# First projections: one subtile's gathers ahead of a tile's scale, and half of the next turned input between the parts of q and k

**Trace summary.** The page is one execution under the profiler, slowest core; times in us unless marked ns, Lnnn a source line. Parts: engine busy times, 40 slices in busy tenths (PEclk is TensorE's granted clock), DMA queues, the critical chain, the costliest instruction groups (busy, mean ns, idle before and its releaser), DMA issues. The chain is left out here.

```text
span 2906.6 us, 49366 instructions
## 1 busy us (share of the span) xinstructions
PE 2476.0 (85%) x15174; PEld 1604.0 (55%) x15190; DVE 1960.2 (67%) x5524; ACT 1446.0 (50%) x3366; POOL 1095.6 (38%) x1556
## 2 busy tenths in 40 slices
PE   6785998677799999968777994899679999996998
PEld 5664997344433333347667993677553333334776
DVE  5564887665688878756665884665568887874444
ACT  3332554222358778733334552343456877874443
POOL 4653444766422223316563446662131222230000
PEclk9887999888889999989988996999788999998999
DMA  3434554544634545343435554331373454534000
GB/s 116 151 115 132 179 179 157 176 148 149 163 72 87 116 94 103 95 144 120 149 133 163 178 177 160 91 114 51 127 182 73 82 116 94 103 95 153 30 32 27
DMA packets 251508, 350.78 MB, mean 121 GB/s; under 512 B 42437, under 2 KB 200694, under 8 KB 245110
## 3 DMA queue, kind: packets, MB, share of 16 engines
q1 hardware_dynamic: 212854, 242.71, 32.0%
q0 software_dynamic: 38400, 104.91, 10.1%
HBM read 196.80 MB, written 149.92 MB: 119 GB/s over the span
## 5 line engine op out<-in xcount | busy, mean ns | idle before, releaser
L1299 DVE CUSTOM_DVE_ANT_0 attn_heads_masked_s<-attn_heads_s_ps,attn_heads_causal 128x768 bf16<-128x768 f32 (+7 forms) x1024 | 726.5, 754 | 145.7 <-PE attn_heads_s_ps L1101 130.8
L1218 ACT ACTIVATE attn_heads_probs<-attn_heads_st_ps 128x512 f32<-128x512 f32 (+3 forms) x1536 | 663.1, 494 | 238.2 <-PE attn_heads_st_ps L1120 224.4
L1136 PE MATMUL attn_heads_o_ps<-attn_heads_probs,attn_v_sb 128*32 128x512 f32 (+3 forms) x3072 | 330.4, 503 | 0.2
L1609 POOL DMA_INDIRECT xs_dram<-moe_route_xn,rows_at x256 | 257.2, 1005 | 180.1 <-DVE rows_at L1877 108.2
L1043 POOL TENSOR_SCALAR_AFFINE_SELECT attn_heads_probs<-attn_heads_probs 128x512 f32<-128x512 f32 x256 | 163.3, 638 | 370.0 <-ACT attn_heads_probs L1218 364.9
L1120 PE MATMUL attn_heads_st_ps<-attn_heads_more_st 99*128 99x512 bf16 x960 | 261.6, 329 | 0.1
L1101 PE MATMUL attn_heads_s_ps<-attn_heads_more_st 96*128 96x512 bf16 (+1 forms) x960 | 246.7, 335 | 13.4 <-DMA attn_heads_more_st<-k_dram 8.3
L2105 POOL DMA_DIRECT2D ys_dram<-moe_expert_y_sb x288 | 157.5, 547 | 244.2 <-DVE moe_expert_y_sb L2223 244.1
L1120 PEld LDWEIGHTS attn_heads_st_ps<-attn_heads_more_st 99*128 99x128 bf16 x960 | 84.5, 97 | 213.1 <-ACT attn_heads_probs L1218 157.9
L2137 PE MATMUL moe_expert_gu_ps<-moe_w_hi,moe_expert_xT_hi 128*128 x576 | 189.5, 329 | 1.4 <-DVE moe_expert_xT_lo L2205 1.4
L1101 PE MATMUL attn_heads_s_ps<-attn_stack 96*128 96x512 bf16 (+2 forms) x576 | 157.6, 358 | 26.3 <-DVE attn_heads_row_max L1299 11.3
(11 more groups left out here) (276 smaller groups left out, 6128.1 us busy)
## 6 DMA issues: line engine op xcount, KB each, us to landing
moe_expert_x_sb<-xs_dram SPq DMA_DIRECT2D x288, 128.0 KB, 2.1
ys_dram<-moe_expert_y_sb POOLq DMA_DIRECT2D x288, 128.0 KB, 2.1
o_dram<-attn_heads_oT SPq DMA_DIRECT2D x64, 256.0 KB, 6.0
moe_route_w_raw<-in_L_ffn_we_dram SPq DMA_DIRECT2D x96, 128.0 KB
q_dram<-attn_proj_parts SPq DMA_DIRECT2D x32, 384.0 KB, 2.8
k_dram<-attn_proj_parts SPq DMA_DIRECT2D x32, 384.0 KB, 2.8
x_mid<-moe_route_x_sb SPq DMA_DIRECT2D x16, 512.0 KB
attn_v_sb<-o_dram SPq DMA_DIRECT2D x32, 256.0 KB
```

What stands on the lines that cost most here:

```text
L1136: last = pe.matmul(o_ps[h * VW:(h + 1) * VW, use % OB, TILE - w:TILE], v_sb[:, at:at + VW], probs[:, G % NR, h, 0:w], start=(j == 0), stop ...
L1218: act.activation(probs[:, G % NR, h, 0:w], st_ps[:, v % NB, 0:w], ACT.Exp, scale=scale)\
L1299: dve.tensor_tensor_reduce(out=masked_s[:, use % 4, 0:w], in0=s_banks[:, at * TILE:at * TILE + w], in1=causal[:, SEQ - w:SEQ], scale=1.0, ...
L1609: pool.indirect_dma_start(xs_dram, bass.IndirectOffsetOnAxis(rows_at[:, n * SUB + s, k:k + 1], 0), xn[:, n % RX, s, :], None).then_inc(sca ...
```

**Starting point.**

| | before |
|---|---|
| median of 3 runs | 2897.75 us (2895.61 to 2902.35) |
| profiled execution, its own time | 2908.34 us |
| its span in the profile | 2906.6 us |
| PE, DVE, ACT, POOL busy in the span | 2476.0, 1960.2, 1446.0, 1095.6 us |
| 665 to 700 us (one tile of the stage): PE, DVE, ACT, POOL busy of 35 us | 25.25, 19.24, 11.29, 22.10 us |
| the same stretch: granted TensorE clock, DMA busy share | 0.85, 0.47 |
| longest waits, 555 to 760 us: ScalarE's normalising for GpSimd's shift | 104.9 us in 7 waits |
| the same stretch: VectorE's remainders for ScalarE's first parts | 63.9 us in 7 waits |
| the same stretch: GpSimd's gathers for VectorE's adding | 36.6 us in 5 waits |

**Computes.**

```python
x = L0_attn_x                                        # 4 x 1024 tokens of 256
x = x + 0.5 * _L0_ffn_ref(_layernorm(x), ...)        # 16 experts, top 4 of each token, and a shared one
x = x + _L0_attn_ref(_layernorm(x), Wq, bq, Wk, bk, Wv, bv, Wo, bo)   # its projections: the stage that is changed
x = x + 0.5 * _L0_ffn_ref(_layernorm(x), ...)
x = x + 0.5 * _L1_ffn_ref(_layernorm(x), lut, gate_idx, up_idx, down_idx)   # weights are lut[idx]
x = x + _L1_attn_ref(_layernorm(x), Wq, Wk, Wv, Wp)
x = x + 0.5 * _L1_ffn_ref(_layernorm(x), lut, ...)

def _layernorm(x):
    return (x - mean(x)) / sqrt(var(x) + 1e-5)
```

**Change tried.** In the first projections GpSimd issues the gathers of one subtile of tile t+1, not of two, ahead of the scale of tile t; those of the other three follow the scale (for t = 0 this was so already). The copy of the first turned half of tile t+1 (`x_hi` on ScalarE, `x_lo` on VectorE) moves from the end of tile t's list to a place between the parts of q and k; the second half stays at the end. The last two quarters of the masks move ahead of `third(t, 2)`.

```diff
                 for t in range(TILES):
-                    ahead = 2 if t else 1
                     if combine and t + 1 < TILES:
-                        for s in range(ahead):
-                            gather((t + 1) * SUB + s)
+                        gather((t + 1) * SUB)
                     rstd_of(t)
                     if combine and t + 1 < TILES:
-                        for s in range(ahead, SUB):
+                        for s in range(1, SUB):
                             gather((t + 1) * SUB + s)
...
                     first(t, 3)
+                    if combine and t + 1 < TILES:
+                        x_hi(t + 1, 0)
                     second(t, 2)
                     second(t, 3)
...
                     if t + 1 < TILES:
-                        for kd in range(KD):
-                            x_hi(t + 1, kd)
+                        x_hi(t + 1, 1)
...
                     take_first(t, 3)
+                    some_masks(t, 2)
+                    some_masks(t, 3)
+                    if combine and t + 1 < TILES:
+                        x_lo(t + 1, 0)
                     third(t, 2)
...
-                    some_masks(t, 2)
-                    some_masks(t, 3)
                     third(t, 3)
                     if combine and t + 1 < TILES:
-                        for kd in range(KD):
-                            x_lo(t + 1, kd)
+                        x_lo(t + 1, 1)
```

**Effect.** The edit hardly moved the run time (-0.38%).

The changed kernel takes 2897.78 us (median of 20 runs, 2884.43 to 2912.01) against 2909.98 us for the kernel before (20 runs, 2895.24 to 2922.95, the three of above among them). The ratio is 0.9962, with a 95% interval of 0.9949 to 0.9976: faster by about 11 us, where 31 us were forecast. The profiled execution has a span of 2895.6 us, 11.0 us less than before.

What follows compares the result with a forecast made beforehand. Bound by a scale-to-scale loop: ScalarE waits for GpSimd's shift, whose scale waits behind gathers. Five tiles at 5.7 us (28.5), second about 2, last about 0.7: 31 us of 2897.75, so 2867 us, range 2857 to 2884.

Steps and rivals of the forecast that it cites:

- 31 us were forecast: Whole gain of 2897.75 us: five tiles at 5.7 us (28.5 us), second tile about 2, last about 0.7.
- The scale's wait: GpSimd: with four gathers ahead of the scale, not eight, it starts 5.0 us sooner, 1.2 us after the moments.
- about 2: Gain in us given for the second tile, whose moments come late.
- The loop shortens by about 0.7 us more: Masks ahead of one third part of 0.68 us; lookups and second turned half hang on them: about 0.7 us.
- the five loops that were summed at 5.7 us each: Scale-to-scale loops of five tiles: 5.0 us from the earlier scale and about 0.7 from the masks, 28.5 us together.
- the last one, summed at 0.7 us: The last tile's term in the sum: a gain of about 0.7 us.
- whether their data come in time for the adding: Twelve gathers after the scale: adding some 19 us after the shift, last gather starting some 14 us after; data just in time.
- the second tile's gathers that the prediction read for the data's landing: Second tile, already in the new order: last gather starts 553.59, adding 557.24, 3.65 us later, after a 7.28 us wait.
- The way to a slower time that was named: Twelve gathers landing late, waits like 7.28 us in six tiles against 5.7 gained: loss about 10 us, 2908 us; slower 0.03.
- Nearly all should reach the end: The stage has no other path of that length beside it, so nearly all of 31 us should reach the end.
- a third of 31 us kept: Allowance behind the range 2857 to 2884 us: a partly late landing would keep a third to a half of the gain.

**Why the prediction came out too large.**

The main cause: the change puts twelve gathers behind a tile's scale in place of eight, and the last four are issued while TensorE turns the second half of the tile; TensorE's report of that half is then raised late, and ScalarE learns 0.8 to 4.2 us late that the half is ready. That lateness is 14.2 us over six tiles, about half of what the earlier scale wins. With only the moment of these four gathers changed, held until the half was turned, the lateness was 0.04 us at most, and the eight tiles' shifts (the shift is the last step of a tile's scale) lay within 198.0 us: 202.4 with the change as made, 217.5 before. That kernel, on another chip, took 0.9914 of the time before (0.9881 to 0.9947); the change as made takes 0.9962 (0.9949 to 0.9976).

- The scale's wait was read rightly. With four gathers ahead of it and not eight, the way from VectorE's adding for a tile to that tile's shift fell from 17.8 to 12.8 us in each of five tiles, the 5.0 us that the prediction summed; in the second tile it fell by 3.05 us, for which "about 2" was given. Over the seven loops from shift to shift 28.1 us came back.
- "The loop shortens by about 0.7 us more", from masks that stand ahead of one third part, is the step that failed. From a shift to the next tile's adding it became 2.0 us longer on average in the second to seventh tile (14.62 to 16.63 us), not 0.7 us shorter, and 1.0 us longer in the first: 13.0 us in sum. So the five loops that were summed at 5.7 us each came out 1.0 to 4.4 us shorter, 3.2 on average, and the last one, summed at 0.7 us, 2.9 us longer. Less the late reports the way would have been 16.63 - 2.37 = 14.26 us, so by this estimate the move of copies and masks is worth about 0.4 us a tile; alone it moved the time by nothing that could be measured (1.0007, 0.9986 to 1.0027).
- Ahead of that stands an omission: the prediction asked of the twelve gathers only whether their data come in time for the adding. They do; the second pair follows the first after 4.78 us, before and after, in every tile from the third on. What else runs while they are issued was not asked. The end of gathering moved from 10 us after the shift to over 15 us after it, across the turning of the second half, which ends 12.5 to 13.9 us after it.
- The trace of the kernel before had a sign of it, in the second tile's gathers that the prediction read for the data's landing. From 537 to 565 us gathers follow each other there almost without a pause. TensorE's last look-up in that stretch ended at 561.42 us, but reports of these look-ups were still being raised at 562.51, 565.33 and 566.79, the last at least 5.4 us late; VectorE's, at 562.00 and 562.62, were 0.01 us behind its instructions. Nothing in that tile waited for those reports.
- The way to a slower time that was named, data landing late in every tile as in the second (7.28 us), did not come: the second tile alone waits, 6.90 us.
- "Nearly all should reach the end" missed 2.0 us more. From the eighth shift to VectorE's first work of the next phase, the heads, it took 33.54 us and not 31.51. The earlier masks push two third parts back, so k's first store goes out 10.9 us after the eighth shift and not 8.0. The four kernels that have this move and keep the store of the sum (512 KB a tile, what the adding made) took 33.2 to 33.7 us, the kernel with the gathers alone 31.7. But so did the one that has the move and leaves out the store of the sum, with k's stores just as late. That the late stores of k cost time only beside the store of the sum would fit, and was not tried by itself.
- The sum of the profiled executions: 28.1 us won, less 13.0 and 2.0, is 13.1 us in the stage; the rest of the program differs by 2.1 us the other way, which leaves the 11.0 us by which the spans differ.
- The forecast time counted from 2897.75 us, the median of three runs; twenty runs of the kernel before gave 2909.98 us, so the gain has to be read from the ratio: that the changed kernel's 2897.78 us is so near the start of the forecast is chance. And a third of 31 us kept, which the prediction allowed for, would be 2887 us, beyond the 2884 at which its range ended.

What stays open is by which path the gathers delay TensorE's reports. The DMA engines were full in that stretch before the change too (share 1.06), with no lateness, so full engines alone are not enough. Nor are they needed: in the kernel before, when TensorE's reports came 5.4 us late in the second tile, the DMA share was 0.35 (561.5 to 566.8 us) and GpSimd was busy for 4.31 of the 5.30 us, mostly with gathers. Other traffic seems to add to it: with 512 KB of stores a tile left out and all gathers in place the lateness halved (7.2 us in sum, one run). The Trainium skill, page "Perfetto Trace Analysis", section "Tensor Engine Instruction (MATMUL, LD_WEIGHTS)", says that the end of a matmul in a profile is estimated and that its semaphore is sent only when PSUM has acknowledged the write. The trace agrees that the two can part: 0.03 us in one kernel, 4.16 us in the other. Which of these steps the gathers hold up, no run here shows.

**What to carry to other kernels.**

Work that is taken off a critical queue goes somewhere: before counting the gain, list what every engine does in the stretch into which it moves, not only whether its own result comes in time. When a wait ends microseconds after the instruction that should have ended it, look for what else was in flight, and test the moment apart from the amount: here one added wait, which moved four gathers by 2.1 to 3.6 us, took the late reports away. A step that was 0.03 us in every tile of a profile is not a constant of the kernel; it was so under that overlap. Where a trace already has one stretch in the new order, look there at every engine's reports, not only at the step that the change is about.

**What the runs showed of the hardware that was not expected.**

TensorE's report of a finished transpose reached ScalarE up to 4.16 us late, and up to 5.84 us with the gathers alone, while the matmuls behind the transposes went on at their usual pace (11 of them in 2.75 us, in the disturbed tile as in the undisturbed ones). By the recorded semaphores it is TensorE's reports that come late, several of them in one burst (four from 695.34 to 695.49 us), while VectorE's in between are 0.01 us behind its work. It happened where GpSimd was issuing indirect gathers or had ended within the last 2 us (in one tile with the gathers alone, the issue ended at 572.70 us, the transposes at 574.48, and the copy came at 574.98). With the same gathers issued 2.1 to 3.6 us later it did not happen. Full DMA engines were not needed: with a DMA share of 0.35 a report came at least 5.4 us late in the kernel before.

A gather's issue mostly takes 0.94 to 0.95 us, but 2.56 us where it starts with VectorE's bf16 compares, in the kernel before as in the changed one (at 668.10 us beside masks from 668.15 to 669.85). The Trainium skill, page "SBUF — State Buffer", section "SBUF: two separate sides", tells that VectorE in its fast modes locks GpSimd out of a port that it needs to write DMA descriptors. The row agrees in size: 2.56 less 0.95 is 1.61 us, and the compares take 1.70 us. The next gather, at 670.97 us, took 2.87 us beside an f32 adding that ended at 673.01.
